# Two-layer gated cross-attention kernel: shared layer-0 keys, layer-1 values spread by DMA, output products one step behind, first stage reordered

### Which function is being tuned?

```python
# x: (8, 128, 128), ctx: (8, 77, 128); 16 query heads of 8 elements
def L0_xattn(x, y):                    # 8 key/value heads, two query heads share one
    q, k, v = bit_linear(x, wq), bit_linear(y, wk), bit_linear(y, wv)
    out = softmax(q @ k.T / sqrt(8)) @ v
    return bit_linear(layernorm(out) * ln_gamma + ln_beta, wo)
# bit_linear: rms-norm and 8-bit rounding per row, weights rounded to -1, 0, 1 times their mean
x = x + tanh(g_xattn[0]) * L0_xattn(layernorm(x), ctx)
x = x + tanh(g_ffn[0]) * top2_of_8_experts(layernorm(x))          # silu, 128 -> 256 -> 128
x = x + tanh(g_xattn[1]) * L1_xattn(layernorm(x), ctx, ctx)       # 16 key/value heads, biases
x = x + tanh(g_ffn[1]) * mixed_weight_ffn(layernorm(x))           # gelu, 128 -> 512 -> 128
```

### What does the change do?

In layer 0 two query heads share a key head. The columns of the queries are reordered on the host so that both halves use the same keys: one block of keys and one of values per batch serves both halves, so that a key product covers 2 batches instead of 4, and a value product 64 columns instead of 128. Layer-1 values are made by one product per batch (77 x 128), in the last two steps of layer-0 attention, copied to SBUF by ScalarE, and spread into their head blocks by 12 DMAs on the sync queue; GpSimd clears the target. The output product follows one step behind the scores (LAG 1, so the output transposes come at step 3, not 4). In layer 0 the maxima run three steps ahead, and their transpose stands ahead of the next maxima product. In the first stage ScalarE rounds the weights, the weights are finished in parts, the queries of wave 0 come ahead of the second wave of context, and the second waves are made inside the attention steps.

```diff
-AHEAD_A = 4
-LAG = 2
+AHEAD_A = [3, 4]
+TURN_M = [1, 2]
+LAG = 1
...
+Z_Q, Z_K, Z_V, Z_O, Z_ALL = 0, 256, 384, 448, 576
...
+RUNS = [(h, c, max(h * NK, c * CH), min((h + 1) * NK, (c + 1) * CH)) for h in range(HG) for c in range(NC)]
+RUNS = [run for run in RUNS if run[2] < run[3]]
...
-Q0_TURN, Q0_MAKE = 1, 2
+Q0_TURN, Q0_MAKE = 4, 5
+K0_LATE, K0_MASK = [2, 6], [3, 6]
...
-        kblk = [early_room(128, HALVES * B * ROOM).rearrange("p (a b s) -> p a b s", a=HALVES, b=B),
-                sb("kblk1", [128, HALVES, B, ROOM])]
+        kblk0 = early_room(128, B * ROOM).rearrange("p (b s) -> p b s", b=B)
+        kblk = [kblk0.unsqueeze(1).to_broadcast([128, HALVES, B, ROOM]), sb("kblk1", [128, HALVES, B, ROOM])]
...
+        vm0 = sb("vm0", [CH, B, NC, SIDES, VW])
+        vm = [vm0[:, :, :, :, :].unsqueeze(3).to_broadcast([CH, B, NC, HALVES, SIDES, VW]),
+              sb("vm1", [CH, NC, B, NGR, VW])[:, :, :, :, :].rearrange("p c b g e -> p b c g e")]
+        vm1 = vm[1]
+        vm[1] = vm1.rearrange("p b c (a r) e -> p b c a r e", a=HALVES)
+        vtok = vm0[0:NK, :, :, :, :].rearrange("s b c g e -> s (b c g e)")[:, 0:B * D].rearrange(
+            "s (b g e) -> s b g e", b=B, g=NGR)
...
+                if layer:
+                    n, first, weights = WB, i * WB, w1[:, W_K + 128 * a:W_K + 128 * (a + 1)]
+                else:
+                    n, first, weights = WB // 2, i * WB + a * WB // 2, w0q[:, Z_K:Z_V]
                 product((f"k{layer}", a, i), ring,
-                        lambda p: [(p[:, 0:WB * NK].rearrange("p (b s) -> p b s", b=WB), weights[:, col:col + 128],
-                                    y4[:, i * WB:(i + 1) * WB, 0:NK])])
-            def context_values(layer, b, ring):
-                weights = w1 if layer else w0q
-                wait_read(pe, (f"y{layer}T", b // WB))
-                product((f"v{layer}", b), ring,
-                        lambda p: [(p[0:CH, c * 128:(c + 1) * 128], y4[:, b, c * CH:(c + 1) * CH],
-                                    weights[:, W_V:W_O]) for c in range(NC)])
+                        lambda p: [(p[:, 0:n * NK].rearrange("p (b s) -> p b s", b=n), weights,
+                                    y4[:, first:first + n, 0:NK])])
+            def context_values(b, ring):
+                wait_read(pe, ("y0T", b // WB))
+                product(("v0", b), ring,
+                        lambda p: [(p[0:CH, c * 64:(c + 1) * 64], y4[:, b, c * CH:(c + 1) * CH],
+                                    w0q[:, Z_V:Z_O]) for c in range(NC)])
+            def values_by_key(i):
+                wait_read(pe, ("y1T", i))
+                product(("v1", i), "t",
+                        lambda p: [(p[0:NK, k * D:(k + 1) * D], y4[:, b, 0:NK], w1[:, W_V:W_O])
+                                   for k, b in enumerate(batches(i))])
...
+                    if layer:
+                        pe.wait_ge(sem(f"spread_values{b // WB}"), 16 * len(RUNS))
+                    else:
+                        wait_read(pe, ("v0", b))
...
+            def turn_maxima_of(layer, i):
+                n = i + TURN_M[layer]
+                if n % HALVES == 0 and n < STEPS:
+                    turn_maxima(layer, n // HALVES)
             def attention(layer, beside):
                 for i in range(LOOP):
                     if i < STEPS:
                         scores(layer, i)
-                    if i + AHEAD_A < STEPS:
-                        scores_for_max(layer, i + AHEAD_A)
-                    if i % 2 == 0 and i // 2 + 1 < B:
-                        turn_maxima(layer, i // 2 + 1)
+                    if layer == 0:
+                        turn_maxima_of(layer, i)
...
-            idle_products(24)
+            idle_products(20)
             pe.wait_ge(sem("loaded_const"), 16)
             turn_context(0, 0)
-            idle_products(6)
+            idle_products(3)
+            turn_queries(0, 0)
             pe.wait_ge(sem("w0q"), 1)
             for a in range(HALVES):
                 keys(0, a, 0, "o")
-            turn_queries(0, 0)
             queries(0, 0)
-            turn_context(0, 1)
-            context_values(0, 0, "o")
-            for n in range(HALVES):
-                scores_for_max(0, n)
-            context_values(0, 1, "o")
+            scores_for_max(0, 0)
+            scores_for_max(0, 1, "s")
+            scores_for_max(0, 2)
+            pe.wait_ge(sem("w0q"), 2)
+            context_values(0, "o")
             turn_maxima(0, 0)
-            for n in range(HALVES, AHEAD_A):
-                scores_for_max(0, n)
             def beside_layer0(i):
-                if i % 2 == 0 and 2 <= i // 2 + 2 < B:
-                    context_values(0, i // 2 + 2, "t")
+                if i % 2 == 0 and i // 2 + 1 < B:
+                    context_values(i // 2 + 1, "t" if i else "o")
+                if i == 0:
+                    turn_context(0, 1)
                 if i == Q0_TURN:
                     turn_queries(0, 1)
-                if i == Q0_MAKE:
-                    queries(0, 1)
-                if i < HALVES:
-                    keys(0, i, 1, "o")
+                if i in K0_LATE:
+                    keys(0, K0_LATE.index(i), 1, "o")
                 if i == POST_STEP + 5:
                     turn_post0(0)
                 if i == POST_STEP + 6:
+                    pe.wait_ge(sem("w0q"), 3)
...
+                    values_by_key(0)
                 if i == POST_STEP + 9:
                     turn_experts(0)
+                    values_by_key(1)
...
-                if n in VALUES_AT:
-                    for b in VALUES_AT[n]:
-                        context_values(1, b, "t")
...
+            sp.wait_ge(sem("v1_cleared"), NC)
+            for i in range(WAVES):
+                wait_read(sp, ("v1", i))
+                for h, c, f0, f1 in RUNS:
+                    sp.dma_start(vm1[f0 - c * CH:f1 - c * CH, i * WB:(i + 1) * WB, c, :, h * HD:(h + 1) * HD],
+                                 vtok[f0 - h * NK:f1 - h * NK, i * WB:(i + 1) * WB, :, h * HD:(h + 1) * HD]).then_inc(
+                                     sem(f"spread_values{i}"), 16)
...
             inverse_root("ctx0")
+            inverse_root(("q0", 0))
             pool.wait_ge(sem("loaded_const"), 16)
-            for v in vm:
+            for v, n in ((vm0, SIDES), (vm1, NGR)):
                 for c in range(NC):
                     pool.tensor_copy(v[:, :, c, :, HG * HD:VW],
-                                     mv4[:, c, :].unsqueeze(1).unsqueeze(1).to_broadcast([CH, B, NGR, HG])).then_inc(
+                                     mv4[:, c, :].unsqueeze(1).unsqueeze(1).to_broadcast([CH, B, n, HG])).then_inc(
                                          sem("sums_column"), 1)
-            inverse_root(("q0", 0))
             inverse_root(("q0", 1))
+            pool.wait_ge(sem("pv_done"), 3)
+            for c in range(NC):
+                pool.memset(vm1[:, :, c, :, 0:HG * HD], 0.0).then_inc(sem("v1_cleared"), 1)
...
+            def values_by_key(i):
+                key = ("v1", i)
+                move(key, vtok[:, i * WB:(i + 1) * WB, :, :],
+                     bank(key)[0:NK, :].rearrange("s (b g e) -> s b g e", b=WB, g=NGR))
...
+            act.wait_ge(sem("winv"), 1)
+            for n, (a, b) in enumerate(w0part.values()):
+                ins = act.activation(w0q[:, a:b], w0[:, a:b], ACT.Identity, scale=winv[:, n:n + 1], bias=magic[:, 0:1])
+            ins.then_inc(sem("w0_rounded"), 1)
+            def round_context(i):
+                round_tiles(lambda k: yq[:, k, :], lambda k: y[:, k, :], "ctx0", batches(i), NK, 1)
+            def round_queries(w):
+                round_tiles(lambda k: lin[:, w, k, :], lambda k: mid[:, w, k, :], ("q0", w), range(WB), 128, 2 + w)
+            round_context(0)
+            round_queries(0)
             turned_context(0, 0)
+            turned("q0T", 0)
             act.wait_ge(sem("loaded_const"), 16)
+            queries(0, 0)
             mask_keys0(1, 0)
-            queries(0, 0)
-            turned_context(0, 1)
+            round_context(1)
             def beside_layer0(i):
-                if i == 1:
-                    mask_keys0(1, 1)
+                if i == 0:
+                    turned_context(0, 1)
+                if i == 2:
+                    round_queries(1)
+                if i in K0_MASK:
+                    mask_keys0(K0_MASK.index(i), 1)
...
+                    n = i + TURN_M[layer]
+                    turned = n % HALVES == 0 and n < STEPS
+                    if turned and layer == 0:
+                        shift_queries(layer, n // HALVES)
+                    if i + AHEAD_A[layer] < STEPS:
+                        maxima(layer, i + AHEAD_A[layer])
+                    if turned and layer:
+                        shift_queries(layer, n // HALVES)
+                    if layer == 0 and i == 3:
+                        dequantise(lin_tile(1), ("q0", 1), range(WB), 128, "lin_q0", 4)
...
```

(138 more changed lines are left out.)

24 lines of the change are left out of this document (9 added, 15 removed).

### Where does the old version spend its time?

How to read it: one execution, slowest core, us unless ns; L and a number is a source line. 1 busy time by engine, 2 the same in 40 slices (tenths; PEclk the granted TensorE clock), 3 DMA queues, 4 the chain that set the end, 5 groups by cost and what they waited for, 6 DMA issues and landing times.

```text
span 250.7 us, 4920 instructions
## 1 busy us (share of the span) xinstructions
PE 226.2 (90%) x1888; PEld 170.1 (68%) x1888; DVE 143.8 (57%) x456; ACT 105.6 (42%) x220; POOL 27.6 (11%) x52
## 2 busy tenths in 40 slices
PE   0897679999998799979999999889999988999895
PEld 0883455777776457657868677656776766899895
DVE  4899793665786572763855353863465417255421
ACT  4466135333466535262426514235344552401353
POOL 0701000000211211010112000030001103012000
PEclk9999999999999889999999999999999999999999
DMA  6999000000000000000000000000000000020011
GB/s 196 380 406 431 18 0 3 0 4 0 3 1 3 0 3 0 0 0 0 4 0 3 0 0 3 0 0 3 1 3 4 0 3 0 0 87 0 3 42 42
DMA packets 5196, 10.29 MB, mean 41 GB/s; under 512 B 830, under 2 KB 4014, under 8 KB 4663
## 3 DMA queue, kind: packets, MB, share of 16 engines
q1 hardware_dynamic: 5175, 10.00, 10.8%
HBM read 9.47 MB, written 0.53 MB: 40 GB/s over the span
## 4 chain that ended last, share of the span: by engine, by line
PE 74%; DVE 13%; ACT 5%; POOL 3%; issue 3%; DMA 2%; ACTq 0%; DVEq 0%; POOLq 0%
PE ps_s L257 17%; PE ps_a L257 14%; PE ps_t L257 11%; PE ps_o L418 9%; PE ps_o L345 9%; PE ps_t L250 6%; PE ps_o L257 3%; PE ps_t L589 3%; POOL rstd L656 2%; DVE mx L1017 2%; DMA mw<-in_ctx 2%; DVE lin L1003 1%; ACT attn L766 1%; DVE st L938 1%; DVE x L1139 1%
## 5 line engine op out<-in xcount | busy, mean ns | idle before, releaser
L786 ACT ACTIVATE p<-ps_s 103x768 f32<-103x768 f32 x32 | 26.0, 812 | 44.3 <-PE ps_s L257 44.3
L1017 DVE TENSOR_REDUCE mx<-ps_a 128x8 f32<-128x616 f32 x32 | 25.6, 799 | 23.7 <-PE ps_a L257 23.3
L418 PEld LDWEIGHTS ps_o<-moe,p 128*128 128x128 f32 x256 | 30.5, 192 | 4.3 <-issue 4.1
L418 PE MATMUL ps_o<-moe,p 128*128 128x128 f32 x256 | 31.3, 275 | 0.3 <-DVE x L1139 0.3
L1139 DVE SCALAR_TENSOR_TENSOR x<-ps_o,cw,x 128x128 f32<-128x128 f32 x64 | 18.0, 344 | 17.7 <-PE ps_o L418 17.6
L345 PE MATMUL ps_o<-p,vm 103*36 103x128 f32 x384 | 27.3, 277 | 0.0
L345 PEld LDWEIGHTS ps_o<-p,vm 103*36 103x36 f32 x384 | 18.8, 112 | 7.6 <-issue 6.9
L655 POOL TENSOR_SCALAR nin<-mv 128x4 f32<-128x4 f32 (+2 forms) x13 | 2.9, 223 | 148.7 <-DVE mv L941 104.1
L917 ACT ACTIVATE q<-ps_o,mb 128x128 f32<-128x128 f32 x32 | 9.1, 368 | 21.6 <-PE ps_o L257 15.0
L805 ACT ACTIVATE p<-ps_s 128x1024 f32<-128x1024 f32 x8 | 8.2, 1024 | 21.3 <-PE ps_s L257 21.3
L257 PE MATMUL ps_a<-linT,moe 128*128 128x512 f32 x32 | 16.8, 651 | 0.0
(11 more groups left out here) (162 smaller groups left out, 367.8 us busy)
## 6 DMA issues: line engine op xcount, KB each, us to landing
tw<-in_tw SPq DMA_DIRECT2D x2, 2048.0 KB, 14.0
moe<-in_moe SPq DMA_DIRECT2D x2, 1024.0 KB, 6.7
x<-in_x SPq DMA_DIRECT2D x1, 512.0 KB, 5.6
base<-in_base SPq DMA_DIRECT2D x2, 256.0 KB, 6.3
attn<-mb_row SPq DMA_DIRECT2D x1, 512.0 KB, 3.5
out<-x SPq DMA_DIRECT2D x8, 64.0 KB, 1.5
mw<-in_w SPq DMA_DIRECT2D x1, 384.0 KB, 4.5
w<-in_w SPq DMA_DIRECT2D x1, 384.0 KB, 5.8
```

The source lines that it names most:

```text
L418: ins = pe.matmul(p[:, k * D:(k + 1) * D], hT[:, n % 2, c, k * TOK:(k + 1) * TOK], moe2[:, n % E0, c, :], start=(c == 0), stop=(c == CK0 - 1))
L786: act.activation(p32[0:CH, n % PRING, :, :], bank(key)[0:CH, :, 0:NC * TOK], ACT.Exp).then_inc(bank_free(key), 1)
L1017: dve.tensor_reduce(mx[:, b % 3, a, :].rearrange("t (r c) -> t r c", r=SIDES)[:, :, 32:32 + HG], bank(key)[:, :, 0:KEYS].rearrange("t r (h ...
```

### What were the times without the change?

| | |
|---|---|
| median of 3 runs (lowest, highest) | 251.52 us (250.67, 251.63) |
| profiled execution: time, span | 252.76 us, 250.7 us |
| TensorE matmul (PE) busy | 226.2 us (90%) |
| VectorE (DVE) busy | 143.8 us (57%) |
| ScalarE (ACT) busy | 105.6 us (42%) |
| GpSimd (POOL) busy | 27.6 us (11%) |
| granted TensorE clock, mean | 0.992 |
| chain that ended last | PE 74%, DVE 13%, ACT 5%, POOL 3%, issue 3%, DMA 2% |

### Faster or slower?

The kernel now needs 2.8% less time.

The changed kernel took 244.08 us (median of 4 runs, 242.76 to 245.93) against 251.42 us before (250.67 to 251.63): ratio 0.972, 95% interval 0.965 to 0.979. It is faster by about 7.3 us; the forecast was 239.5 us with a range of 235.5 to 243.5.

The account below looks back on a forecast made before the run. The prediction took TensorE to set the pace in the expert stage. Its terms, 251.5 - 6.2 + 1.2 - 1.3 - 1.2 - 4.0 - 1.0, gave 239.0 us; with 0.5 us for new waits 239.5 us, range 235.5 to 243.5.

Parts of the forecast that it names:

- Value products out of the expert stage: Expert stage, TensorE: the 48 layer-1 value records, 6.2 us busy and all on the path, vanish: -6.2 us.
- The same values as wide products at the end of layer 0: End of layer-0 attention: eight wide products, sixteen records, 2.1 us, about half hidden in TensorE's idle time: +1.2 us.
- no wait for the spreading DMAs: Layer-1 values: DMAs start near 75 us and are wanted near 160 us, so no wait counted.
- Early start: First stage, 24 to 40 us: TensorE idles 3.8 us; scores start several us earlier, gaps shrink: -4 us.
- Halved columns of the layer-0 values: Layer-0 value products: moving columns halve, weight loads stay, 48 records fall from 6.9 to 5.6 us: -1.3 us.
- Halved columns of the layer-0 keys: Layer-0 key products: eight records at 0.35 us busy lose nearly half: -1.2 us.
- Lag of one without exposed exponentials: Attention, both layers: output product one step behind scores finds exponentials ready; shorter drains give about -1 us.
- half of the drains: Ends of attention: half of the about -1 us forecast for the shorter drains of both layers.
- the allowance for new waits: Whole kernel: 0.5 us added to the summed 239.0 us for new waits.

### Why the direction was right and the time too low

The forecast was 239.5 us, the measured median 244.08 us, against 251.42 before. Stretches below are from the profiled execution of each kernel. **The main cause of the gain is that the layer-1 value products left the expert stage, where TensorE is the bound.** With them alone put back the kernel took 250.67 us, 0.5% under the kernel before; first to last expert output took 66.21 us instead of 60.64. In the median the rest of the change brings about 1 us, but that kernel ran with a lowered clock in all ten runs. At one mean clock (0.992 to 0.993) the spans are 250.3 to 251.1 us before, 246.5 and 246.8 with these products put back, and 241.6 to 242.0 changed: the move of the values is worth some 4.9 us and the rest some 4 us.

- *Value products out of the expert stage, forecast -6.2 us.* Measured -5.57 us. The mechanism held; the group's busy time, 6.2 us, is a little more than what it holds up.
- *The same values as wide products at the end of layer 0, forecast +1.2 us, with no wait for the spreading DMAs.* Measured +1.03 us. The first DMA was issued at 83.2 us, not near 75 as forecast, the last at 95.3; the values are wanted after 151 us, and no wait of TensorE names them. In the kernels with these DMAs 2.2 to 2.3 us of the measured time lie outside the span, in those without them 1.8 to 2.2, mostly 2.0; what takes them was not looked into.
- *Early start, cheaper layer-0 values and keys, forecast -4.0, -1.3 and -1.2 us: the early start is the step that failed.* The first scores did start 5.76 us sooner, 23.01 against 28.77 us. But the last scores of layer 0 started only 1.43 us sooner and the first hidden product 1.47 us. I had counted 3.8 us of idle TensorE time, between 24 and 40 us, as won for good and had not priced the new steps. In the same stretch the changed kernel still idles 2.48 us: 1.35 us for VectorE's second wave of context and 1.13 us for ScalarE, which now rounds the second wave's queries ahead of an exponential. Scores 0 to 6, among which the second waves' work now lies, took 0.97 us more; scores 6 to 12, 0.93 us more; scores 12 to 15, 2.43 us more. Of these 4.33 us, 1.11 are idle time; the other 3.2 are mostly work that before lay ahead of the first scores or behind the last (a maxima product, an output product, transposes of the second context wave and of the rounded outputs) and the dearer order of transposes, told next. Work that is put off or brought forward is not saved.
- *Where that went.* First, the transpose of the maxima now stands between two 64-row products. With it put back behind the second of them, six middle steps took 16.99 us instead of 18.02, 0.34 us per pair; over layer 0 that kernel's trace shows 0.84 us, and at full clock its spans are 239.4 and 239.6 us against 240.5. Second, the last shift of queries waits behind VectorE's rounding of the first wave's outputs, and TensorE waits 1.29 us for the shift. With the rounding one step later that wait went, another of 2.15 us came, for the rounding itself, and the kernel took 247.67 us, in part under a lowered clock (0.50 from 74 to 76 us). VectorE, busy 8.88 of the 10 us from 60 to 70 us, is what TensorE waits for either way.
- *Halved columns of the layer-0 values, forecast -1.3 us.* From the start of a product to the next instruction it fell from 0.81 to 0.69 us, about 1.0 us over eight. Right in kind; the slower pairs hid it.
- *Halved columns of the layer-0 keys, forecast -1.2 us.* The eight records were busy 2.7 us before and 1.7 after, 1.0 us less. Right in kind too.
- *Lag of one without exposed exponentials, forecast -1.0 us over both layers.* Layer 1 alone gave -1.41 us: with lag two put back there, the last expert output to the end took 92.82 us instead of 91.41. The drain is 2.40 us shorter and the 16 steps 0.99 us longer, as the two transposes of a pair no longer stand side by side. In layer 0 last scores to first hidden product took 13.14 us before and 13.10 after; the shorter drain paid for the value products there.
- *The clock, in no term of the forecast.* The kernel before pays 1.64 us at the first hidden products, at a granted clock of 0.57. In the changed kernel's first profile that is gone; in its second a drop came at about 81 us, down to 0.50 from 82 to 84 us. The changed kernel had a mean clock of 0.998 or more in two of ten runs, the kernel before in 16 of 24. With five idle products (ones by ones, which nothing reads) in a 1.35 us wait of TensorE at 25 us the median was 242.88 us, without them 244.66, side by side; with six runs each and overlapping intervals that is likely the clock, and not shown. The Trainium skill describes a gate that halves the clock of an idle TensorE in "TensorE: Matmul & The Clock Gate", section Part 1: The HAM clock gate; the traces agree with its two levels: the granted clock read 0.50 (1.2 GHz) from 27 to 29 us in one profile and 1.00 (2.4 GHz) over most of each.

The sum: up to the experts the forecast had -5.3 us (with half of the drains and the allowance for new waits) and the trace -1.47, a miss of 3.8; the experts missed by 0.6, layer 1 was 1.0 better: together 3.4 of the 4.6 us between 239.5 and 244.08. The 1.2 us left are put down to the clock: the one run of the four at a mean clock of 1.00 took 242.76 us, 1.3 below the median.

Two things stay open: how often the changed kernel itself loses the clock at 26 us, since neither of its two profiles shows it and only times and mean clocks speak for it; and what the early start would bring if the waits for ScalarE and VectorE in the steps were taken out, which no run here does.

### What carries over to other kernels?

Work taken out of a stage in which the engine hardly idles comes back nearly in full (5.57 us of 6.2 us busy). An earlier start won by pushing work into later, full steps is mostly given back there (5.76 us sooner, 1.43 left), so price the steady step as well as the first one. Keep products of the same row shape next to each other, and transposes next to transposes. Where the median lies well above what the best profile says, compare the mean granted clock of the runs, find the wait ahead of a drop in a profile, and try idle products in it.

### What did the runs show of the hardware that was not expected?

- A 128-row transpose moved between two 64-row products cost 0.34 us per pair of steps, with the same instructions and no wait.
- Halving the moving columns of a float32 product from 128 to 64, with 103 weight columns, took 19 ns off the 281 ns of a record.
- A lowered clock is not tied to one place. Kernels with the same first stage had it from 26 us on, at 74 us, at 81 us, or not at all. Where it came first, scores 0 to 3 took 13.0 us (in two kernels) and 11.3 us (in the third) instead of 9.9.
